# Maxima on rows of their own, shifted products of 128 rows, and unread products around the start of a softmax stage

## Chip, cores and metric

One Trainium2 chip, all 8 of its NeuronCores. Each core runs the same program on its own inputs: four cores share a batch, each core owns one quarter (512) of its batch's 2048 query rows. Nothing is exchanged between cores. The metric is the device time of the slowest core in microseconds (us).

Names used below: PE is TensorE (matrix products; PEld its weight loads), DVE or VectorE, ACT or ScalarE, POOL or GpSimd, SP or SyncE, which here only issues DMAs. PSUM is the memory that products write to; the SBUF holds operands.

## What is computed

A transformer block with a linear-attention half and a softmax-attention half with experts, cut to what matters:

```python
# first half, per batch: causal linear attention with state, then a feed-forward
x = x + linear_attention(layernorm(x, g1, b1), Wq, Wk, Wv, Wo)   # T = 2048, D = 256, H = 16 heads of 64
x = x + gelu(layernorm(x, g2, b2) @ Wf1) @ Wf2                    # 1024 hidden
x = layernorm(x_in + x)
# second half: softmax attention, 16 heads whose key width is only KPH = 8
scores = einsum('bhsk,bhtk->bhst', Q[..., :8], K) / sqrt(8)
attn = softmax(scores, axis=-1)                                   # over 2048 keys
ao = einsum('bhst,bhtv->bhsv', attn, V)                           # value width 8
mla_out = concat([ao, 0]) @ o_w + o_b
out = hs + 0.3 * moe(mla_out)                                     # 8 experts, two best, 256 -> 512 -> 256
return layernorm(x + out)
```

The softmax needs, for each query and head, the maximum of its 2048 scores before the exponentials.

## The kernel before

The program has three stages, each a block in which every engine has its own list of instructions. Between blocks all engines meet at a barrier. The tensors `ks`, `qs` and `v_all` are handed from the first stage to the second.

**Stage one** (`linear_attention_stage`) goes through the 2048 rows in four steps of 512 and produces the keys, the values and the core's own queries for the second half. Its last piece of work on PE comes after the loop over the steps: `own_queries_early()`, three unread products (`keep_busy(3)`, line 1005; they write the PSUM bank `A[0]`, which is overwritten afterwards), `turn_last()`, `own_queries()`, the last keys and `last_values()` (line 1030). Behind that, ScalarE and VectorE take the results, VectorE splits queries and keys into three bf16 parts each, and SP, ScalarE and POOL issue the DMAs that carry them into `qs` or out to scratch memory. SP's last issue is the store of the last values (line 274).

**Stage two** (`softmax_attention_stage`) computes scores from bf16 parts. For each head a stack of `STACK` = 72 rows (3 query parts by 3 key parts by 8) gives an f32-accurate score in one bf16 product. `ks` and `qs` have 128 partitions and room for four heads (`KEY_SETS`). A product reads partitions 0 to `ROWS` − 1 = 95. Partitions 64 to 95 are set beforehand on POOL (`clear_stacks`, lines 368 and 371): `ks` to −1 in every bf16 element, `qs` to 0; the stacks then overwrite partitions 0 to 71.

Each head's scores are computed twice:

- *raw* products (line 1543): 128 queries by 512 keys. Two of them fill one unit of 1024 keys in a PSUM pair of banks (`S1`, two of them), and one VectorE reduction (line 1436) takes its maximum. A head has 8 units, 16 raw products.
- When the head's 8 units are reduced, VectorE takes the larger halves (line 1444), POOL splits the maxima into three bf16 parts (lines 1393 to 1399), PE turns them (`turn_tops`, line 1554), VectorE copies them to `top_rows` (line 1450), and SP moves them by DMA to partitions 72 to 74 of the head's `qs` (`load_shift`, line 1327). There they meet the −1 of `ks`.
- *shifted* products (line 1573): 128 keys by 512 queries, minus the maximum. 16 per head. They alternate between the two banks `S2`; ScalarE takes the exponential (line 1520) into `pt`.
- `weigh` (line 1584, written `av` in the trace): `pt` times values, four products side by side per group of four shifted ones, 64 groups (quads) in all.

PE's order is written out by hand. It first issues `LEAD` = 26 raw products (13 units: all 8 of head 0 and 5 of head 1), with the turn of head 0's maxima behind the first unit of head 1. Then for every quad it interleaves four shifted products with four raw ones (five in every second quad, for the first 12 quads), followed by the `weigh` of the quad before. A raw unit waits until VectorE has taken the unit before last; a shifted product waits until ScalarE has taken the one before last.

At the end of stage two PE issues ten unread products (`keep_busy`, line 1625, in groups of 2, 4 and 4) between the last sums.

**Stage three** (`experts_stage`) computes the output projection, the routing and the experts. Its first PE work is line 1881, whose result ScalarE takes at line 1856.

Of the kernel before, what the change touches and what calls it, by code (L numbers as in the profile page):

```python
# [5 lines left out]
F32 = mybir.dt.float32  # L6
# [7 lines left out]
P = 128  # L14
# [93 lines left out]
def linear_attention_stage(nc, a, scratch, hand, ec):  # L108
# [6 lines left out]
    with ctx:  # L115
# [188 lines left out]
        def _(pool):  # L304
# [58 lines left out]
            def clear_stacks():  # L363

                pool.wait_ge(rstd_ready[2], STEPS - 1)
                pool.wait_ge(k_full, STEPS * PAIRS)
                for h in range(KEY_SETS):
                    pool.memset(ks[64:ROWS, h, :].bitcast(F32), TWO_MINUS_ONES).then_inc(hand.k_minus, 1)
                pool.wait_ge(hand.k_minus, KEY_SETS)
                pool.wait_ge(q_full, STEPS * PAIRS)  # L370
                pool.memset(qs[64:ROWS, :, :].bitcast(F32), 0.0).then_inc(hand.q_clear, 1)
                pool.wait_ge(hand.q_clear, 1)
                pool.memset(v_all[:, :, :, :], 1.0).then_inc(hand.v_set, 1)
                pool.wait_ge(hand.v_set, 1)
# [457 lines left out]
        def _(pe):  # L832
# [171 lines left out]

            def keep_busy(n):

                pe.wait_ge(hidden_ready, STEPS * FC)
                for _ in range(n):
                    pe.matmul(A[0][:, :], kw[:, 0, :], feat_own[:, 0, :], start=True, stop=True)

# [16 lines left out]
            def last_values():  # L1027
                for t in range(NT):
                    for c in range(DC):
                        last = pe.matmul(LAST_V[:, t * LAT:(t + 1) * LAT], feat3[:, c, t * P:(t + 1) * P], vw[:, c, :],  # L1030
                                         start=(c == 0), stop=(c == DC - 1))
                last.then_inc(v2_full, 1)
# [121 lines left out]
            own_queries_early()  # L1154
            keep_busy(3)
            turn_last()
            own_queries()
            project(A[0][:, :], lambda c: kw[:, c, :], lambda c: feat3[:, c, :], proj_full)
            last_values()


# [18 lines left out]

GROWTH = 6

TAIL = H * KEY_TILES - LEAD - GROWTH + PARTIALS

# [54 lines left out]
def softmax_attention_stage(nc, a, scratch, w1, w2, ec, hand):  # L1239
# [4 lines left out]
    with ctx:  # L1244
# [68 lines left out]
        def _(sp):  # L1313
# [10 lines left out]
            def load_shift(g):  # L1324

                sp.wait_ge(rows_ready, g + 1)
                sp.dma_start(qs[STACK:STACK + PARTS, g % KEY_SETS, :].rearrange("r (q s) -> r q s", s=P),
                             top_rows[:, g % 2, :]).then_inc(shift_ld[g % 2], 16)
# [197 lines left out]
        def _(pe):  # L1526
# [35 lines left out]
            def shifted(r):  # L1562
# [8 lines left out]
                elif r >= 2:  # L1571
                    pe.wait_ge(exp_done, r - 1)
                pe.matmul(score_bank(r), ks[0:ROWS, h % KEY_SETS, c * P:(c + 1) * P], qs[0:ROWS, h % KEY_SETS, :],  # L1573
                          start=True, stop=True).then_inc(shifted_full, 1)

            def weigh(k):
# [9 lines left out]
                last.then_inc(av_quad, 1)  # L1586

            for k in range(LEAD):
                raw_and_turn(k)
            for k in range(H * QUADS):  # L1590

# [32 lines left out]
            pe.matmul(SPREAD, heads[:, :], den[:, 0, :], start=True, stop=True).then_inc(den_spread, 1)  # L1624
            def keep_busy(n):

                pe.wait_ge(exp_done, H * KEY_TILES)
                for _ in range(n):
                    pe.matmul(S2[1][:, :], ks[0:ROWS, (H - 1) % KEY_SETS, 0:P], qs[0:ROWS, (H - 1) % KEY_SETS, :],
                              start=True, stop=True)  # L1630

            sum_last(0)
            weigh(H * QUADS - 1)
            keep_busy(2)
            sum_last(1)
            keep_busy(4)
            pe.wait_ge(last_ready, LATE_HEADS)
            for t in range(NT):
                last = pe.matmul(LAST_TURNED[:, t * P:(t + 1) * P], last_out[:, t, :], ec.ident[:, :], start=True, stop=True)
            last.then_inc(last_turned, 1)  # L1640
            keep_busy(4)

# [357 lines left out]
```

## Time and profile before

| | us |
|---|---|
| runs | 848.3, 867.32, 868.5 (median 867.32) |
| profiled execution | 850.34 |
| its span, slowest core (core 2) | 848.5 |
| its span, fastest core (core 6) | 842.8 |

| engine | busy us | share of span | instructions |
|---|---|---|---|
| PE | 799.5 | 94% | 5338 |
| PE weight loads | 565.6 | 67% | 5338 |
| VectorE | 505.7 | 60% | 955 |
| ScalarE | 357.9 | 42% | 606 |
| POOL | 166.3 | 20% | 249 |

The profile is of one execution and shows the slowest core unless another is named. Times of instructions are in microseconds from the start of that core's span. The page's slices cut the span into 40 equal parts; a digit is a busy share in tenths, and in the row PEclk it is the TensorE clock that was granted, as a share of full speed. In the timeline, neighbouring instructions of one kind are merged (x8 is eight of them), the first number is the start, the second the duration, and brackets hold the idle time before it and what ended that. The durations of matmuls include their latency, so the distance between two starts is the better measure of what one costs PE's queue.

### The profile page before, as it was taken

The page shows a single profiled execution, that of the slowest core. Times are in us where ns is not written, and L with a number is a line of the kernel's source. Part 1 is how long each engine was busy: PE and PEld are TensorE (multiplying, and loading weights), DVE is VectorE, ACT ScalarE, POOL GpSimd, SP SyncE. Part 2 cuts the span into 40 slices and gives each one's busy share as a digit, 9 for nine tenths or more (in the row PEclk, how much of TensorE's full clock was granted, in tenths as well). Part 3 has the DMA queues.
Part 4 walks back from the last instruction along what each step waited for, and adds up shares of the span by engine and source line. Part 5 has one row for each costly group of instructions (what it writes and reads, how often), then busy time and mean ns, then how long its engine had stood idle before and what let it go on. Part 6 is the DMA issues. An engine that isn't in the chain of part 4 may idle for free. (4 is left out here: it accounts for less than half of the span.)

```text
span 848.5 us, 13521 instructions; the slowest of 8 cores (842.8 to 848.5 us)
## 1 busy us (share of the span) xinstructions
PE 799.5 (94%) x5338; PEld 565.6 (67%) x5338; DVE 505.7 (60%) x955; ACT 357.9 (42%) x606; POOL 166.3 (20%) x249
## 2 busy tenths in 40 slices
PE   3999999999999999999999797898999999999897
PEld 2788878888879788888788683122222222389797
DVE  5643564554564554564543557877888887375455
ACT  2731144611263412264322221366777777642121
POOL 2551020003020000010300101046888001100001
PEclk9999999999999999999999999599999999999999
DMA  7410001002010000010000011233343110200000
GB/s 201 119 55 23 1 9 42 1 2 9 2 63 19 1 1 2 13 44 1 30 1 2 1 45 57 71 118 94 123 143 92 31 38 22 53 1 1 1 1 25
DMA packets 20733, 32.98 MB, mean 39 GB/s; under 512 B 7633, under 2 KB 13993, under 8 KB 20417
## 3 DMA queue, kind: packets, MB, share of 16 engines
q0 software_dynamic: 4832, 16.46, 6.8%
q1 hardware_dynamic: 14399, 15.31, 6.5%
q8 instruction: 42, 0.69, 0.3%
q10 hardware_dynamic: 1440, 0.36, 0.3%
q14 instruction: 20, 0.16, 0.1%
HBM read 27.43 MB, written 4.57 MB: 38 GB/s over the span
## 5 line engine op out<-in xcount | busy, mean ns | idle before, releaser
L1436 DVE TENSOR_REDUCE tops<-raw 128x1 f32<-128x1024 f32 x128 | 151.7, 1218 | 35.6 <-PE raw L1543 35.4
L1520 ACT ACTIVATE pt<-shifted 128x512 f32<-128x512 f32 x242 | 132.6, 598 | 44.9 <-PE shifted L1573 44.2
L1543 PE MATMUL raw<-ks,qs 96*128 96x512 bf16 x256 | 95.0, 413 | 11.0 <-PEq L115 4.2
L1573 PE MATMUL shifted<-qs,ks 96*128 96x512 bf16 x242 | 93.8, 394 | 1.8 <-DMA qs<-top_rows 1.1
L1573 PEld LDWEIGHTS shifted<-qs,ks 96*128 96x128 bf16 x242 | 23.0, 98 | 96.4 <-ACT pt L1520 72.0
L958 PE MATMUL num_den<-vt,work 128*128 128x65 f32 x512 | 71.2, 262 | 0.0
L1584 PE MATMUL av<-pt,v_all 128*9 128x512 f32 x512 | 67.8, 602 | 0.1
L958 PEld LDWEIGHTS num_den<-vt,work 128*128 128x128 f32 x512 | 67.3, 192 | 0.0
L848 PE MATMUL upd<-wo,work 128*128 128x256 f32 x256 | 58.0, 379 | 0.8 <-ACT work L771 0.8
L955 PE MATMUL num_den<-state,qT 128*128 128x130 f32 x256 | 55.4, 298 | 1.0 <-ACT work L790 1.0
L490 DVE TENSOR_TENSOR work<-kq,causal 128x512 f32<-128x512 f32 x64 | 41.1, 683 | 21.8 <-PE kq L919 21.8
L848 PEld LDWEIGHTS upd<-wo,work 128*128 128x128 f32 x256 | 47.6, 190 | 8.2 <-issue 1.4
L790 ACT ACTIVATE work<-turn 128x512 f32<-128x512 f32 x32 | 19.2, 599 | 79.7 <-PE turn L836 79.7
L890 PE MATMUL acc<-wv,feat_parts 128*128 128x512 f32 x192 | 51.3, 406 | 0.0
L855 PE MATMUL acc<-feat_parts,shared 128*128 128x512 f32 x180 | 48.6, 416 | 2.1 <-DVE feat_parts L435 2.1
L1543 PEld LDWEIGHTS raw<-ks,qs 96*128 96x128 bf16 x256 | 24.4, 100 | 38.5 <-DVE tops L1436 16.2
L1934 PE MATMUL h<-w,shared 128*128 128x256 f32 x384 | 47.7, 286 | 2.4 <-DVE moe L1801 2.4
L855 PE MATMUL kq<-feat_parts,shared 128*128 128x512 f32 x192 | 47.8, 398 | 2.0 <-DVE kT L479 2.0
L510 DVE TENSOR_SCALAR den<-num_den 128x8 f32<-128x8 f32 x32 | 5.3, 167 | 74.4 <-PE num_den L958 74.1
L1934 PEld LDWEIGHTS h<-w,shared 128*128 128x128 f32 x384 | 47.4, 194 | 3.2 <-DVE shared L1737 2.8
L323 POOL TENSOR_TENSOR rstd<-var_eps,minus_half 128x3 f32<-128x3 f32 (+1 forms) x10 | 7.5, 753 | 214.5 <-DVE var_eps L465 214.5
L766 ACT ACTIVATE vt<-acc 128x512 f32<-128x512 f32 x32 | 19.2, 599 | 72.0 <-PE acc L890 71.9
(243 smaller groups left out, 1386.2 us busy)
## 6 DMA issues: line engine op xcount, KB each, us to landing
w_in<-in_L_ffn_w POOLq DMA_DIRECT2D x16, 512.0 KB, 5.2
ks<-k_parts SPq DMA_DIRECT2D x12, 288.0 KB
x<-in_x POOLq DMA_DIRECT2D x4, 512.0 KB, 5.1
x<-in_L_attn_Wf POOLq DMA_DIRECT2D x4, 512.0 KB, 4.5
x_norm<-in_x POOLq DMA_DIRECT2D x3, 512.0 KB, 5.8
k_parts<-parts SPq DMA_DIRECT2D x12, 128.0 KB, 2.4
qs<-q_parts SPq DMA_DIRECT2D x15, 72.0 KB
kT<-in_L_attn_Wk SPq DMA_DIRECT2D x1, 1024.0 KB, 10.0
```

What stands on the lines that cost most here:

```text
L490: v.tensor_tensor(att[:, 8 * (q // 2) + q % 2:8 * (q // 2) + 8:2, :], KQ[q % 2][:, :].rearrange("p (h s) -> p h s", h=4), causal[:, :].rea ...
L848: last = pe.matmul(dst, lhs(c), rhs(c), start=(c == 0), stop=(c == chunks - 1))
L855: last = pe.matmul(dst, lhs(i, c), rhs(j, c), start=(k == 0), stop=(k == len(products) - 1))
L890: last = pe.matmul(A[half][:, :], feat_parts[:, i, c, ch * P:(ch + 1) * P], wv[:, j, c, half * 512:half * 512 + 512], start=(c == 0 and i ...
L955: pe.matmul(into, qT[:, pair, ch * P:(ch + 1) * P], state[:, pair, :, :].rearrange("p o w -> p (o w)"), start=True, stop=False)
L958: last = pe.matmul(into[:, o * (DH + 1):(o + 1) * (DH + 1)], att[:, 2 * pair + o, :], vt[:, 2 * pair + o, :], start=False, stop=(o == 1))
L1436: v.tensor_reduce(tops[:, g % 2, tile, half:half + 1], S1[u % 2][:, :], axis=AX.X, op=ALU.max)\
L1520: s.activation(pt[:, r % (2 * PARTIALS), :], score_bank(r), ACT.Exp, scale=KPH ** -0.5).then_inc(exp_done, 1)
L1543: last = pe.matmul(S1[unit % 2][:, part * 512:(part + 1) * 512], qs[0:ROWS, h % KEY_SETS, tile * P:(tile + 1) * P], ks[0:ROWS, h % KEY_SET ...
L1573: pe.matmul(score_bank(r), ks[0:ROWS, h % KEY_SETS, c * P:(c + 1) * P], qs[0:ROWS, h % KEY_SETS, :], start=True, stop=True).then_inc(shift ...
L1584: last = pe.matmul(AV[q * VM:q * VM + VW, :], v_all[:, quad * PARTIALS + q, h, :], pt[:, r % (2 * PARTIALS), :], start=(quad == 0), stop=( ...
L1934: last = pe.matmul(H2[t][:, 0:D], h1[:, e % 2, h, j, t * P:(t + 1) * P], w2[:, e, j // 2, w, (j % 2) * D:(j % 2 + 1) * D], start=(j == 0 a ...
```

## The change

Four things, with everything else left as it is:

1. The maxima go to partitions 96 to 98 of `qs` (`ROWS:ROWS + PARTS`) instead of 72 to 74. POOL sets partitions 64 to 127 of `ks` and `qs` instead of 64 to 95. Raw products still read partitions 0 to 95, and so read zeros of `qs` in 72 to 95 and no maxima. Shifted products now read all 128 partitions.
2. `keep_busy` of stage one takes its moving operand and its target. Six more unread products of it are issued behind `last_values()`, into the bank `U`.
3. `keep_busy` of stage two is moved ahead of the lead and takes the number of rows and the head. In the lead, behind every raw product with odd k from 3 on (12 places), `RAMP_FILL` = 1 unread product of 96 rows into `S2[1]` is issued.
4. The ten unread products at the end of stage two read 128 rows instead of 96.

```diff
@@ clear_stacks (POOL)
-                    pool.memset(ks[64:ROWS, h, :].bitcast(F32), TWO_MINUS_ONES).then_inc(hand.k_minus, 1)
+                    pool.memset(ks[64:P, h, :].bitcast(F32), TWO_MINUS_ONES).then_inc(hand.k_minus, 1)
...
-                pool.memset(qs[64:ROWS, :, :].bitcast(F32), 0.0).then_inc(hand.q_clear, 1)
+                pool.memset(qs[64:P, :, :].bitcast(F32), 0.0).then_inc(hand.q_clear, 1)
@@ stage one, PE
-            def keep_busy(n):
+            def keep_busy(n, moving, into):
 
                 pe.wait_ge(hidden_ready, STEPS * FC)
                 for _ in range(n):
-                    pe.matmul(A[0][:, :], kw[:, 0, :], feat_own[:, 0, :], start=True, stop=True)
+                    pe.matmul(into[:, :], kw[:, 0, :], moving[:, 0, :], start=True, stop=True)
...
-            keep_busy(3)
+            keep_busy(3, feat_own, A[0])
             turn_last()
             own_queries()
             project(A[0][:, :], lambda c: kw[:, c, :], lambda c: feat3[:, c, :], proj_full)
             last_values()
+            keep_busy(6, feat3, U)
@@ constants
 GROWTH = 6
+RAMP_FILL = 1
@@ load_shift (SP)
-                sp.dma_start(qs[STACK:STACK + PARTS, g % KEY_SETS, :].rearrange("r (q s) -> r q s", s=P),
+                sp.dma_start(qs[ROWS:ROWS + PARTS, g % KEY_SETS, :].rearrange("r (q s) -> r q s", s=P),
                              top_rows[:, g % 2, :]).then_inc(shift_ld[g % 2], 16)
@@ shifted (PE)
-                pe.matmul(score_bank(r), ks[0:ROWS, h % KEY_SETS, c * P:(c + 1) * P], qs[0:ROWS, h % KEY_SETS, :],
+                pe.matmul(score_bank(r), ks[:, h % KEY_SETS, c * P:(c + 1) * P], qs[:, h % KEY_SETS, :],
                           start=True, stop=True).then_inc(shifted_full, 1)
@@ stage two, PE
+            def keep_busy(n, rows, h):
+
+                for _ in range(n):
+                    pe.matmul(S2[1][:, :], ks[0:rows, h % KEY_SETS, 0:P], qs[0:rows, h % KEY_SETS, :], start=True, stop=True)
+
             for k in range(LEAD):
                 raw_and_turn(k)
+                if k % 2 and k >= 3:
+                    keep_busy(RAMP_FILL, ROWS, 0)
...
             sum_last(0)
             weigh(H * QUADS - 1)
-            keep_busy(2)
+            pe.wait_ge(exp_done, H * KEY_TILES)
+            keep_busy(2, P, H - 1)
             sum_last(1)
-            keep_busy(4)
+            keep_busy(4, P, H - 1)
             pe.wait_ge(last_ready, LATE_HEADS)
...
-            keep_busy(4)
+            keep_busy(4, P, H - 1)
```

## Rows read from the trace of the kernel before

**Rows 1.** The page's slices, busy tenths and granted clock.

```profile
PE   3999999999999999999999797898999999999897
PEclk9999999999999999999999999599999999999999
```

**Rows 2.** Cores view, fastest core: span, mean granted clock.

```profile
core 6: 842.8 us, clock 0.988
```

**Rows 3.** Stretches, core 2: length, busy PE, PEld, DVE, ACT, POOL; clock, DMA share, GB/s.

```profile
520.00:530.00 10.00, 5.16 (x25) 2.51 (x24) 7.88 (x13) 2.17 (x3) 2.66 (x6) 0.86 0.40 119
540.00:550.00 10.00, 9.65 (x22) 2.18 (x23) 8.50 (x9) 4.07 (x7) 0.00 (x0) 0.50 0.00 0
550.00:560.00 10.00, 9.55 (x44) 2.04 (x42) 6.37 (x7) 5.15 (x9) 2.26 (x6) 0.78 0.31 107
797.00:800.00 3.00, 2.95 (x14) 2.98 (x15) 0.90 (x3) 0.00 (x0) 0.00 (x0) 0.50 0.00 0
```

**Rows 4.** Stretches of core 6.

```profile
540.00:550.00 10.00, 8.72 (x30) 2.08 (x31) 8.70 (x9) 4.66 (x8) 1.05 (x5) 0.72 0.00 0
797.00:800.00 3.00, 3.00 (x22) 2.74 (x22) 0.97 (x2) 0.00 (x0) 0.00 (x0) 1.00 0.02 5
```

**Rows 5.** Timeline of core 2 around the end of stage one.

```profile
518.70 1.88 PE L848 MATMUL acc<-x_norm,kw 128*128 128x512 f32 x4
520.41 1.95 PE L1030 MATMUL num_den<-vw,x_norm 128*128 128x128 f32 x16
525.28 0.59 SPq L274 DMA_DIRECT2D v_scratch<-work  x1
526.58 1.39 PE L1543 MATMUL raw<-ks,qs 96*128 96x512 bf16 x4 [4.22 <-PEq L115]
527.53 0.84 SPq L1322 DMA_DIRECT2D ks<-k_parts  x1
```

**Rows 6.** Timeline of core 2 in the lead and behind it.

```profile
527.21 9.48 DVE L1436 TENSOR_REDUCE tops<-raw 128x1 f32<-128x1024 f32 x8 [0.25 <-PE raw L1543]
537.57 1.03 PE L1543 MATMUL raw<-ks,qs 96*128 96x512 bf16 x2 [2.14 <-DMA ks<-k_parts]
538.53 0.27 PE L1554 MATMUL spread_den<-identb,top_parts 128*12 128x128 bf16 x1
538.64 1.23 DVE L1436 TENSOR_REDUCE tops<-raw 128x1 f32<-128x1024 f32 x1 [1.75 <-PE raw L1543]
543.13 0.63 PE L1573 MATMUL shifted<-qs,ks 96*128 96x512 bf16 x1
543.98 0.63 PE L1573 MATMUL shifted<-qs,ks 96*128 96x512 bf16 x1
```

**Rows 7.** Timeline of core 2, later.

```profile
555.56 1.05 PE L1584 MATMUL av<-pt,v_all 128*9 128x512 f32 x8
743.68 0.69 ACT L1856 ACTIVATE mlaT<-h,ob 128x512 f32<-128x512 f32 x1 [5.38 <-PE h L1881]
797.05 3.29 PE L1934 MATMUL h<-w,shared 128*128 128x256 f32 x14 [2.39 <-DVE moe L1801]
```

**Rows 8.** Timeline of core 6.

```profile
542.26 0.63 PE L1573 MATMUL shifted<-qs,ks 96*128 96x512 bf16 x1
552.43 1.05 PE L1584 MATMUL av<-pt,v_all 128*9 128x512 f32 x8
739.64 0.69 ACT L1856 ACTIVATE mlaT<-h,ob 128x512 f32<-128x512 f32 x1 [5.38 <-PE h L1881]
792.99 4.23 PE L1934 MATMUL h<-w,shared 128*128 128x256 f32 x35 [2.39 <-DVE moe L1801]
```

**Rows 9.** Core 2: products of 8 and of 128 rows, and the memsets.

```profile
L1924 PE MATMUL h<-b,combT 8*128 8x256 f32 x8 | 2.0, 387 | 0.0
L848 PE MATMUL upd<-wo,work 128*128 128x256 f32 x256 | 58.0, 379 | 0.8 <-ACT work L771 0.8
L368 POOL MEMSET ks<- x4: 945/946/947, 406.5 to 409.2; 32x1024 f32 x4
```

More of the change, by code:

```diff
@@ L1624, in _ @@
             pe.matmul(SPREAD, heads[:, :], den[:, 0, :], start=True, stop=True).then_inc(den_spread, 1)
[L1625 to L1630, printed above, removed]
             sum_last(0)
             weigh(H * QUADS - 1)
-            keep_busy(2)
+            pe.wait_ge(exp_done, H * KEY_TILES)
+            keep_busy(2, P, H - 1)
             sum_last(1)
-            keep_busy(4)
+            keep_busy(4, P, H - 1)
             pe.wait_ge(last_ready, LATE_HEADS)
```

## The prediction

> **What bounds the kernel now.** I read the page's slices first, then cores, stretches around the one conspicuous digit, and finally the timeline there. In the slices [rows 1] PE is at 9 tenths nearly throughout, and its granted clock shows 9 in every slice but one, where it is 5. This is the slice in which the linear-attention stage hands over to the softmax stage. The cores view [rows 2] gives 842.8 us for the fastest core (6), where the slowest (2) has 848.5, so two cores of one execution can be compared. In stretches [rows 3], core 2's clock is 0.86 on average from 520 to 530, 0.50 from 540 to 550, 0.78 from 550 to 560; from the next slice of [rows 1] on it shows 9 again. If it fell and rose once, it was down from 530 − 2.8 = 527.2 to 550 + 4.4 = 554.4 (0.86 means half clock for 2.8 of 10 us, 0.78 for 4.4). PE is busy 9.65 of 10 us between 540 and 550, at half clock. Core 6 [rows 4] averages 0.72 between 540 and 550, half clock for 5.6 us, so it rose at 545.6. The level 0.50 is 1.2 GHz, 1.00 is 2.4 GHz. So the softmax loop is set by PE's in-order queue, and for some 27 us PE works through it at half speed; how much of that is on the path is the question.
>
> The timeline shows why the clock falls [rows 5]. PE's last work of the first stage is the 16 small products of `last_values`, starting at 520.41 and over at 522.36; the first raw product starts at 526.58, after 4.22 us in which PE did nothing. What holds the stages' common barrier is SP, whose last store is issued at 525.28 and takes 0.59, to 525.87; PE follows 0.71 later.
>
> In the lead (26 raw products ahead of the first shifted one) PE is not the bound, even at half clock [rows 6]. VectorE takes its first eight maxima back to back in 9.48 us from 527.21, 1.185 each, and then waits 1.75 us: raw products of head 1 wait for the DMA of its keys and run at 537.57. The first shifted product runs at 543.13. From there PE's queue decides. Core 2 reaches its second group of `av` products at 555.56 [rows 7], 12.43 us after its first shifted product. On core 6, whose clock came back early in that loop, the same distance is 552.43 − 542.26 = 10.17 [rows 8].
>
> **The change, part by part.**
> *Rows 72–74 to rows 96–98, 128-row shifted products.* The same number of DMAs with the same bytes, to other partitions; 256 shifted products with the same 512 columns. The trace has no bf16 product of 128 rows by 512 columns, so I bound it. Below: nothing, since an f32 product of 8 rows by 256 columns has a mean of 387 ns and one of 128 rows by 256 columns 379, 16 times the rows in the same time [rows 9]. Above: in proportion to rows. At half clock neighbouring bf16 products start (543.98 − 543.13) / 2 = 0.425 us apart, since one raw product lies between those two shifted ones [rows 6], so at full clock 0.21; 128/96 would add 0.071 × 256 = 18.1 us. I take zero, as the 8-row product is the row that differs from its partner in rows alone. The five memsets of POOL (0.95 us each [rows 9]) cover 64 partitions instead of 32. They run near 410 us, more than 100 us ahead of the handover. Were they twice as long, 4.7 us, they would still be hidden there, since nothing behind them on POOL is needed before the feed-forward part; without that cover the price would be those 4.7 us. Raw products now meet zeros where the maxima of an older head stood: the same instructions, no time.
>
> *Six unread products at the end of the first stage.* A product of 512 f32 columns shows as two matmuls. Four of them (two products, line 848) start at 518.70 and give way to line 1030 at 520.41, so a product costs 1.71 / 2 = 0.855 us, and six 5.13 us [rows 5]. They begin at about 522.3, end at about 527.4, and nothing but the barrier is behind them. If the barrier waits for PE to be empty, the first raw product starts between 527.7 and 528.1 (0.26 to 0.71 us behind), 1.1 to 1.5 us later than now. If it does not, raw products merely queue and start 0.9 later. I take 1.5. Queued behind the barrier are SP's key loads, POOL's value load, VectorE and ScalarE. SP's first key load waits for a store until 527.53 anyway, so the key DMAs move by only about 0.4.
>
> What of the 1.5 reaches the end? VectorE's eight maxima then run from about 528.7 (raw products at full clock give back 0.2) to 538.2. Head 1's keys land about 0.4 later than now, at 537.9, and the ninth maximum starts at about 538.5; now it is 538.64 [rows 6]. The 1.75 us wait for the keys is the cover that absorbs the delay. Next late is the turning of the first maxima. PE turns them 538.53 − 536.69 = 1.84 us after the eighth maximum ends, and would do so at 540.0, which holds back PE's next raw products by about a microsecond and VectorE's tenth maximum by some 0.4. After that, raw products and filler at full clock save about 0.2 at the first shifted product. Net: +0.2 (bounds −0.5 where keys come early, +1.7 where none is absorbed).
>
> *Twelve unread products in the lead* (k = 3, 5 … 25, one behind each pair). At full clock each takes 0.21, three products 0.64 in VectorE's 1.185 us rhythm: hidden. At half clock three take 1.28, 0.1 more than VectorE needs: 12 × 0.1 + 0.43 for the last = up to 1.6 us if the clock is down.
>
> *The clock.* Now it falls after PE stood 4.2 us. With the six products PE would stand under 1 us at that place, and later at most about 1.3 us for keys and 1.0 for the turned maxima, with a pair plus filler every 1.185. In stage three PE stands 2.39 us on core 2 before 797.05 [rows 7], and the clock is 0.50 from 797 to 800 [rows 3]. On core 6 it stands the same 2.39 us before 792.99 [rows 8], and the clock stays 1.00 [rows 4]. A standstill of 2.4 us can go either way, so I take those of 1.3 for safe. I take full clock through the handover. Its worth: core 6 got its clock back 545.6 − 542.26 = 3.3 us after its first shifted product, core 2 only 554.4 − 543.13 = 11.3 us after. Core 6 gained 12.43 − 10.17 = 2.26 us for those 8.0 us of clock, 0.28 per us. The 3.3 us that core 6 still ran slowly are worth another 0.9. Together 3.2 us. It is kept to the end: from first shifted product to the first ScalarE work of stage three, core 2 takes 743.68 − 543.13 = 200.55 and core 6 739.64 − 542.26 = 197.38, less by 3.2, so none of the 2.26 is lost on the way [rows 7, 8].
>
> The Trainium skill, "TensorE: Matmul & The Clock Gate", Part 1, says the throttled state is the default and that sustained matmul activity releases it. By that rule core 2, with PE busy 9.65 of 10 us, should have been back at full clock before 550, the loop would have nothing to win, and the sum would be the lead's +0.2 alone, 850.5. The row says otherwise (0.50 for that whole stretch [rows 3]), so the rule gets no chance of its own here and the sum goes by the row.
>
> *Ten unread products at the end of the softmax stage* keep number and columns: 0.
>
> **Sum.** −3.2 + 0.2 = −3.0 us. The profiled execution took 850.34 us (span 848.5, 1.9 around it): 847.3. The three runs shown are 848.3, 867.32 (their median) and 868.5. The profiled execution stands 2 us above the lowest and 17 below the median, and nothing in its trace explains the higher two.
>
> **Rivals.**
> (A) The forecast: clock stays up, 847.3. For it: the gap of 4.22 us was the only long one there.
> (B) Clock up, and in addition the brief fall in stage three is missed on the slowest core. From ScalarE's first work of stage three to the end core 2 takes 848.5 − 743.68 = 104.8, core 6 842.8 − 739.64 = 103.2 [rows 2, 7, 8]: another −1.6, 845.7. Where that gap falls shifts with everything before it; some other core probably keeps it.
> (C) The clock falls after all, at the wait for head 1's keys, and returns at some point in the loop because the shifted products keep PE fuller. Gain 1 to 2 us instead of 3.2, about 849.0. For it: two standstills close together at 537 to 540.
> (D) The other side: the six products hold the barrier and the clock falls as before, through the whole handover. Then +1.5 with none absorbed (the keys' cover is used up by the filler, which at half clock outlasts VectorE by 0.1 per pair), hence 850.34 + 1.5 = 851.8, up to 853.5 with all the filler's 1.6. It decides from the point where unread products do not count in keeping the clock up. Against it: f32 products of 512 columns from 518.70 on are of the same kind, and by the 0.86 the clock was still full over them [rows 3, 5].
> (E) 128 rows cost in proportion: 847.3 + 18.1 = 865.4. Against it the 8-row product.
>
> **How the numbers follow.** A 0.48, B 0.10, C 0.20, D 0.15, E 0.03, the rest (a wait I don't see, either sign) 0.04. The predicted time is A's, 847.3. A to D span 845.7 to 853.5. Runs of one and the same program, however, lie between 848.3 and 868.5, 20 us apart. The range takes that in: low 843 (B's gain of 4.6 taken from the lowest run gives 843.7), high 868 (E's 865.4; the higher two runs with a gain between 0 and 3). The likeliest case by itself, against the profiled execution, is 845.5 to 849. A measurement of this kernel tells about 2% from no change, 17 us: only E comes near. Faster by over 2% 0.02, within 2% 0.94, slower by over 2% 0.04.
>
> **What would show it.** Right: granted clock 1.00 from 520 to 560 on most cores; first raw product about 1.5 us after where it is now; ninth maximum within half a microsecond of 538.6; first shifted product to second `av` group in about 9.2 us; shifted products with the same mean at full clock as raw ones. Wrong: 0.50 in any stretch between 525 and 555; a first shifted product more than 1 us later; shifted products longer than raw ones; or a later wait (keys, VectorE) that eats the 3 us before stage three begins.

## The result

| | kernel before | changed kernel |
|---|---|---|
| median of 34 runs, us | 867.53 | 864.17 |
| lowest and highest | 848.3, 972.89 | 846.36, 971.03 |
| ratio, with 95% interval | | 0.9973 (0.9961 to 0.9986) |

Both programs have runs of 846 to 855 us (11 of the 34 before, 16 of the 34 changed) and runs from 863 us up in which some cores, 0 to 3 in the profiled execution of the changed kernel, are granted less clock over long stretches; the ratio and the times below compare runs of the first kind, and the profile is read on cores 4 to 7. The change is a gain of 0.27%, about 2.3 us of 849. That is less than the 2% that count as more than no change, and it lies near the 3.0 us of the prediction's sum. The predicted 847.3, however, was meant for a run like the profiled one (850.34). The median of the changed kernel is 864.17, inside the range and 17 us above the forecast.

The cores view (span, mean granted clock) of the changed kernel:

```profile
core 0: 937.7 us, clock 0.847
core 4: 845.7 us, clock 0.988
core 6: 843.6 us, clock 0.996
```

Stretches of core 4 (length, busy PE, PEld, DVE, ACT, POOL, then the clock, DMA share and GB/s), to be held against [rows 3]:

```profile
520.00:530.00 10.00, 8.77 (x35) 4.21 (x34) 6.42 (x11) 2.14 (x3) 2.29 (x6) 1.00 0.45 124
530.00:540.00 10.00, 7.99 (x22) 2.28 (x22) 8.93 (x10) 1.91 (x1) 0.77 (x4) 0.60 0.49 145
540.00:550.00 10.00, 8.98 (x28) 2.93 (x27) 8.71 (x9) 3.96 (x7) 0.04 (x1) 0.72 0.00 0
```

and of core 6, against [rows 4]:

```profile
520.00:530.00 10.00, 8.46 (x33) 3.81 (x31) 6.46 (x11) 1.73 (x3) 2.08 (x5) 1.00 0.52 145
530.00:540.00 10.00, 6.64 (x25) 1.93 (x25) 9.18 (x10) 1.91 (x1) 0.77 (x4) 0.96 0.36 124
540.00:550.00 10.00, 9.23 (x32) 2.59 (x31) 8.59 (x9) 4.46 (x8) 0.57 (x3) 0.70 0.01 2
```

The clock no longer falls where the stages meet: it is 1.00 up to 530. But it does fall. On core 4 it is down from 532 to 545.6, inside the lead; on core 6 from 539.2 to 546.1, at the end of the lead and the start of the loop. Before, it was down for 27 us on seven cores of eight. The two falls start in different places. On core 4 nothing longer than 0.67 us stands ahead of it; PE does a pair of raw products and one unread one, and stands 0.3 to 0.4 us:

```profile
529.27 0.60 PE L1545 MATMUL raw<-ks,qs 96*128 96x512 bf16 x2 [0.67 <-DVE tops L1438]
530.41 0.61 PE L1545 MATMUL raw<-ks,qs 96*128 96x512 bf16 x2 [0.31 <-DVE tops L1438]
531.63 0.72 PE L1545 MATMUL raw<-ks,qs 96*128 96x512 bf16 x2 [0.40 <-DVE tops L1438]
```

On core 6 PE stands 1.71 us, until it can turn the first maxima, and the clock falls 1.2 us after that:

```profile
538.04 0.22 PE L1556 MATMUL spread_den<-identb,top_parts 128*12 128x128 bf16 x1 [1.71 <-POOL top_parts L1401]
```

The timeline of core 6 of the changed kernel shows the cost at the barrier and what follows, against [rows 5] to [rows 8]:

```profile
519.30 1.95 PE L1030 MATMUL num_den<-vw,x_norm 128*128 128x128 f32 x16
521.08 5.32 PE L1009 MATMUL upd<-x_norm,kw 128*128 128x512 f32 x12
527.58 9.14 DVE L1438 TENSOR_REDUCE tops<-raw 128x1 f32<-128x1024 f32 x8 [0.25 <-PE raw L1545]
536.84 1.22 DVE L1438 TENSOR_REDUCE tops<-raw 128x1 f32<-128x1024 f32 x1
543.54 0.60 ACT L1522 ACTIVATE pt<-shifted 128x512 f32<-128x512 f32 x1 [8.75 <-PE shifted L1575]
552.94 1.05 PE L1586 MATMUL av<-pt,v_all 128*9 128x512 f32 x8
740.19 0.69 ACT L1859 ACTIVATE mlaT<-h,ob 128x512 f32<-128x512 f32 x1 [5.38 <-PE h L1884]
```

These rows give the ruler for all that follows. **T1** goes from the start of the last products (line 1030) to the first raw product, **T2** from there to ScalarE's first exponential, **T3** from there to the second `av` group, and **hand-over** is their sum. "Rest" goes from there to ScalarE's first work of stage three (`mlaT`). Means over the eight cores of one profile (four for the first row of the changed kernel). "Cores" is the mean span of a core over the timed runs, less that of the kernel before on the same chip.

| kernel | T1 | T2 | T3 | hand-over | rest | cores | ratio (95%) |
|---|---|---|---|---|---|---|---|
| before | 6.18 | 17.22 | 11.41 | 34.82 | 187.6 | | |
| changed | 7.66 | 16.99 | 9.06 | 33.71 | 187.7 | | 0.9973 (0.9961–0.9986) |
| changed, again (e9) | 7.66 | 17.69 | 8.56 | 33.91 | 187.9 | −0.9 | 0.9983 (0.9972–0.9994) |
| e1 no products at the end of stage one | 6.18 | 17.86 | 8.85 | 32.89 | 187.7 | −1.8 | 0.9951 (0.9934–0.9968) |
| e2 none in the lead | 7.66 | 16.62 | 9.22 | 33.50 | 187.8 | −0.8 | 0.9969 (0.9957–0.9982) |
| e3 shifted products of 96 rows | 7.66 | 16.89 | 8.86 | 33.40 | 187.6 | −1.1 | 0.9974 (0.9959–0.9989) |
| e4 two per pair in the lead | 7.66 | 17.32 | 8.53 | 33.51 | 187.6 | −1.4 | 0.9955 (0.9940–0.9969) |
| e5 only the 128 rows | 6.18 | 17.07 | 9.34 | 32.58 | 188.0 | −0.8 | 0.9983 (0.9969–0.9997) |
| e7 only one per pair in the lead | 6.18 | 17.93 | 9.54 | 33.65 | 188.4 | −0.6 | 0.9990 (0.9969–1.0011) |
| e6 four at the end instead of six | 6.19 | 17.43 | 8.88 | 32.50 | 187.7 | −2.6 | 0.9975 (0.9952–0.9998) |
| e8 thin places filled | 6.21 | 16.59 | 8.66 | 31.46 | 187.9 | −2.5 | 0.9966 (0.9953–0.9980) |
| e10 = e8, again | 6.19 | 16.48 | 8.66 | 31.33 | 187.7 | −2.5 | 0.9964 (0.9951–0.9977) |
| e11 = e8 with 96 rows | 6.18 | 16.78 | 8.65 | 31.61 | 188.6 | −2.5 | 0.9976 (0.9955–0.9997) |
| e12 = e8 without the nine extra | 6.19 | 16.69 | 8.59 | 31.47 | 187.3 | −2.1 | 0.9971 (0.9959–0.9983) |

Runs e5 to e8 were made on a chip on which the kernel before too took 864.3 us; they are compared with it there, but their T1 to T3 are held against the one profile of before, which is of another chip. Intervals of the ratio are 1 to 2 us wide on each side of the mean, so single parts are told apart by T1 to T3, not by the ratio. The same program profiled twice differs by 0.2 (changed, e9) and 0.1 (e8, e10) in its hand-over, and by up to 0.7 in T2. The ruler agrees with the cores' mean within 0.3 us for e9, e1, e3, e4 and e6: the hand-over of e9 is 0.9 shorter than before, and its cores are 0.9 faster. Elsewhere it promises more than the timed runs give: 2.2 against 0.8 for e5, 3.2 to 3.5 against 2.1 to 2.5 for e8 and e10 to e12, and about half a microsecond too much for e2 and e7.

The timed runs also list the mean granted clock of each core, and 2 × (1 − clock) × span is the time that a core spent at half clock, if nothing else lowers it. On the two chips of e1 to e4 and of e9 to e12 this mean is 30 us before, 19 in e2, 18 in e1, 12 in e9 and 12 in e3, and 6 to 8 in e4, e10, e11 and e12. It is not the same as time lost: e1 has 18 us at half clock and faster cores than e9 with 12, since half clock in the lead is mostly hidden behind VectorE.

### The profile page after: what moved, and what is told of

It is laid out like the page before. It is cut to its first block and busy times, and to the rows that moved or that the text cites. A ratio compares the mean times of both kernels' runs of the same rounds, so it can differ in the third digit from the quotient of the medians.

```text
span 937.7 us, 13569 instructions; the slowest of 8 cores (843.6 to 937.7 us)
## 1 busy us (share of the span) xinstructions
PE 898.8 (96%) x5362; PEld 642.4 (69%) x5362; DVE 507.2 (54%) x955; ACT 361.4 (39%) x606; POOL 166.0 (18%) x249
## 5 line engine op out<-in xcount | busy, mean ns | idle before, releaser
L1575 PE MATMUL shifted<-qs,ks 128*128 128x512 bf16 x242 | 98.7, 413 | 0.7 <-ACT pt L1522 0.6
L1575 PEld LDWEIGHTS shifted<-qs,ks 128*128 128x128 bf16 x242 | 23.2, 99 | 94.4 <-ACT pt L1522 71.0
L958 PE MATMUL num_den<-vt,work 128*128 128x65 f32 x512 | 82.1, 291 | 0.0
L958 PEld LDWEIGHTS num_den<-vt,work 128*128 128x128 f32 x512 | 79.7, 223 | 0.0
L1586 PE MATMUL av<-pt,v_all 128*9 128x512 f32 x512 | 73.1, 645 | 0.1
L848 PE MATMUL upd<-wo,work 128*128 128x256 f32 x256 | 70.1, 437 | 0.8 <-ACT work L771 0.8
L955 PE MATMUL num_den<-state,qT 128*128 128x130 f32 x256 | 63.6, 335 | 0.4
L848 PEld LDWEIGHTS upd<-wo,work 128*128 128x128 f32 x256 | 55.8, 223 | 11.8 <-issue 1.8
L890 PE MATMUL acc<-wv,feat_parts 128*128 128x512 f32 x192 | 57.6, 446 | 0.0
L855 PE MATMUL kq<-feat_parts,shared 128*128 128x512 f32 x192 | 53.3, 434 | 1.1 <-DVE kT L479 1.1
L1545 PEld LDWEIGHTS raw<-ks,qs 96*128 96x128 bf16 x256 | 26.1, 104 | 34.7 <-issue 13.7
```

Source lines behind the costliest of these rows:

```text
L848: last = pe.matmul(dst, lhs(c), rhs(c), start=(c == 0), stop=(c == chunks - 1))
L855: last = pe.matmul(dst, lhs(i, c), rhs(j, c), start=(k == 0), stop=(k == len(products) - 1))
L890: last = pe.matmul(A[half][:, :], feat_parts[:, i, c, ch * P:(ch + 1) * P], wv[:, j, c, half * 512:half * 512 + 512], start=(c == 0 and i ...
L955: pe.matmul(into, qT[:, pair, ch * P:(ch + 1) * P], state[:, pair, :, :].rearrange("p o w -> p (o w)"), start=True, stop=False)
L958: last = pe.matmul(into[:, o * (DH + 1):(o + 1) * (DH + 1)], att[:, 2 * pair + o, :], vt[:, 2 * pair + o, :], start=False, stop=(o == 1))
L1545: last = pe.matmul(S1[unit % 2][:, part * 512:(part + 1) * 512], qs[0:ROWS, h % KEY_SETS, tile * P:(tile + 1) * P], ks[0:ROWS, h % KEY_SET ...
```

## The experiments

Theory 1, drawn from the profile of the changed kernel: PE's late arrival at the barrier costs 1.48 us; the clock in the lead falls where PE does little, not only where it stands still; and either the 128 rows or the filler brings it back earlier. Its rivals stand in each expectation.

### Taking one part away: e1, e2, e3

```diff
 # e1
-            keep_busy(6, feat3, U)
 # e2
-RAMP_FILL = 1
+RAMP_FILL = 0
```

> The changed kernel without the six unread products at the end of stage one; everything else as changed. Theory 1 (the clock in the lead goes by how much PE does per unit, and the 128-row shifted products bring it back sooner): the first raw product is again 6.2 us behind the start of the last values' last products (7.66 in the changed kernel), the clock is at 0.50 from about 527 as before, the lead is slowed by the filler at half clock (first raw product to first exponential about 18 us against 17.04 before), and from there to the second av group takes 9.5 to 10 us against 11.68. Sum about 1 us under the kernel before, about 1 above the changed one. Theory 2 (the six products do all the good): the second av group is as late as before, 11.7 us behind the first exponential, and the kernel is 0 to 1 us above the kernel before.

> The changed kernel without the twelve unread products in the lead. Theory 1: with raw products alone in the lead the clock falls in its first 5 us, at about 530, on all cores; VectorE still sets the lead (first raw product to first exponential about 16.8 us), and the 128-row products bring the clock back in the loop (first exponential to second av group 9.5 to 10). Time about equal to the changed kernel, within 0.5 us. Theory 2 (the twelve products are what holds the clock): the clock falls as in theory 1 but comes back as late as before (11.7 us), 2 us above the changed kernel.

```diff
 # e3, in all five places that the change touches; the filler of the lead streams keys
-  ks[:, h % KEY_SETS, c * P:(c + 1) * P], qs[:, h % KEY_SETS, :]
+  ks[0:ROWS, h % KEY_SETS, c * P:(c + 1) * P], qs[0:ROWS, h % KEY_SETS, :]
-  qs[ROWS:ROWS + PARTS, ...
+  qs[STACK:STACK + PARTS, ...
-                    keep_busy(RAMP_FILL, ROWS, 0)
+                    for _ in range(RAMP_FILL):
+                        pe.matmul(S2[1][:, :], ks[0:ROWS, 0, 0:P], ks[0:ROWS, 0, 512:1024], start=True, stop=True)
```

> The changed kernel with the maxima back on partitions 72 to 74 and shifted products of 96 rows; the six products at the end of stage one and the twelve in the lead stay (the twelve stream keys instead of queries, 96 rows as before). Theory 1: the clock falls in the lead as in the changed kernel and, once down, comes back only with the av products, so first exponential to second av group is 11 to 11.7 us; time 2 us above the changed kernel, level with the kernel before. Rival: the number of rows does nothing to the clock, only the unread products do; then 8.4 to 9.5 us as in the changed kernel, and the same time as it.

Measured: e1 has the fastest cores of the three (−1.8). I had expected it about 1 us above the changed kernel, and it came out about 1 us below. T1 is back at 6.18, the clock is down at the start of the lead (core 2 of e1: mean 0.78 from 520 to 530), and the filler brings it back within 7 to 10 us. Core 2 is the one core on which it then stays up:

```profile
520.00:530.00 10.00, 5.74 (x25) 2.69 (x24) 7.49 (x12) 2.09 (x3) 2.24 (x6) 0.78 0.47 130
530.00:540.00 10.00, 7.11 (x25) 2.01 (x22) 9.06 (x11) 1.91 (x1) 0.78 (x4) 0.88 0.49 139
540.00:550.00 10.00, 8.46 (x38) 2.25 (x38) 8.85 (x9) 5.48 (x10) 2.26 (x6) 1.00 0.02 5
```

On the other seven cores the clock falls again between 536 and 540, about where PE waits for the turn of the first maxima, and is back by 541 to 547; T3 is 8.85 on the mean, not the 9.5 to 10 that I expected. So the six products give nothing that the filler does not give, at least not for what they cost. Without the filler (e2) the clock falls at 530 to 534 on all cores and returns by 548; T3 is 9.22, so the rows bring it back without the filler too, as theory 1 said and its rival (11.7) did not. e3 went against theory 1. I had expected 11 to 11.7 with 96 rows; seven cores have 8.2 to 8.9, and only core 7 has 11.67. Its stretches show the state of before, PE busy 9.96 of 10 us at half clock:

```profile
530.00:540.00 10.00, 6.29 (x24) 1.96 (x25) 9.18 (x11) 1.91 (x1) 0.77 (x4) 0.94 0.34 111
540.00:550.00 10.00, 9.96 (x27) 2.59 (x28) 7.91 (x8) 4.39 (x8) 0.90 (x5) 0.50 0.01 2
```

With 96 rows the return is possible but can fail. In e2 the clock was back before the second `av` group on every core. In the timed runs e3 can't be told from the changed kernel at all: the ratios are 0.9974 and 0.9973, and e3 and e9 both have 12 us at half clock. Beside the filler, then, the 128 rows have no worth that these runs show. One more thing differs in e3: its filler streams keys where that of the changed kernel streams queries, so the two are not apart in the rows alone.

### One part alone: e5, e7

e5 is the kernel before plus the rows, e7 the kernel before plus the twelve products in the lead.

```diff
 # e5, against the changed kernel
-            keep_busy(6, feat3, U)
-RAMP_FILL = 1
+RAMP_FILL = 0
 # e7, against e3
-            keep_busy(6, feat3, U)
```

> The kernel before with only the maxima moved and the shifted products at 128 rows; no unread products at the end of stage one nor in the lead. Theory 1 (the rows bring the clock back in the loop by themselves, and the six products only cost their 1.48 us at the barrier): last values to first raw product 6.2, clock at 0.50 from about 525 to about 543, first raw product to first exponential 17.0, from there to the second av group 9.2; 2.1 us under the kernel before, 0.3 to 0.5 under the changed kernel. Rival (the rows do nothing without a warm start or the filler): second av group at 11.4 to 11.7, level with the kernel before.

> The kernel before with only the twelve unread products in the lead (96 rows, streaming keys); shifted products of 96 rows, nothing at the end of stage one. Theory 1: the filler brings the clock back inside the lead (it did so when only the six end products were missing), first raw product to first exponential about 17.5 to 18, second av group 8.2 to 9 behind it on most cores, 11.7 on those where the clock falls again at the wait for keys. About 1.5 to 2 us under the kernel before. Rival: with 96 rows everywhere the clock comes back only with the av products: 18 and 11.5, 1 us over the kernel before.

The rows alone take T3 from 11.41 to 9.34 and change nothing ahead of it: 2.2 us off the hand-over, twice what the whole change brings there. In e5's core 3, the clock averages 0.80 from 550 to 560, half clock for 4.0 us, so it is back at 554.0. Stretches of that core:

```profile
540.00:550.00 10.00, 7.54 (x18) 1.27 (x16) 8.91 (x10) 1.91 (x1) 0.77 (x4) 0.50 0.28 81
550.00:560.00 10.00, 9.14 (x35) 2.37 (x33) 8.05 (x9) 6.27 (x11) 2.25 (x6) 0.80 0.08 22
```

Its timeline shows where the second `av` group starts, which ends the hand-over:

```profile
560.18 1.05 PE L1585 MATMUL av<-pt,v_all 128*9 128x512 f32 x8
```

The timed runs show less of it (cores −0.8). Their mean clocks give 3.9 us less at half clock than the kernel before has on that chip, not 7; at the prediction's 0.28 us per microsecond of clock that is an estimate of 1.1 us. The profiled execution was a good one, or the kernel before does better on this chip than in its one profile; there is no profile of it there. The filler alone (e7) gains 1.2: T3 is 8.2 to 9.4 on six cores and 11.7 on two, and T2 is 0.7 longer, since three products at half clock outlast VectorE. By the cores' mean (−0.8 and −0.6) and by the ratios, e5 and e7 can't be told apart.

### The barrier: e6

```diff
-            keep_busy(6, feat3, U)
+            keep_busy(4, feat3, U)
```

> The changed kernel with four unread products at the end of stage one instead of six. They end at about 525.7, before SP's last issue at 525.9. Theory 1 (what the six cost is PE's late arrival at the barrier): last values to first raw product is back at 6.2 to 6.3 us instead of 7.66, PE stands about 0.9 us and the clock still does not fall at the hand-over; the wait for head 1's keys is longer by 1 us instead, so the clock falls there as often. 0.5 to 1.5 us under the changed kernel. Rival: the barrier is not what costs; then 7.66 stays or the time is the changed kernel's within 0.3 us.

T1 is 6.19. The timeline of e6's core 0 shows the last products and a first raw product with 0.79 us of idle time instead of 4.22, and its stretches from 520 to 540 are at full clock:

```profile
523.45 1.95 PE L1030 MATMUL num_den<-vw,x_norm 128*128 128x128 f32 x16
529.63 1.02 PE L1545 MATMUL raw<-ks,qs 96*128 96x512 bf16 x4 [0.79 <-PEq L115]
```

```profile
520.00:530.00 10.00, 9.21 (x34) 4.88 (x35) 6.75 (x11) 2.04 (x3) 2.10 (x5) 1.00 0.35 102
530.00:540.00 10.00, 6.39 (x25) 1.59 (x22) 9.71 (x11) 2.74 (x3) 0.81 (x3) 1.00 0.49 164
```

Four products keep the clock as six do at that place and end before SP arrives. The 1.48 us are all PE's lateness. The cores are 2.6 us faster than before, as much as in e8 (below) on the same chip, though this mean rests on three runs.

### Filling the thin places: e4, e8, and e9 to e12 on one chip

```diff
 # e4
-RAMP_FILL = 1
+RAMP_FILL = 2
 # e8 and e10, against the changed kernel (e12 has the first two edits only)
-            keep_busy(6, feat3, U)
+            keep_busy(4, feat3, U)
-RAMP_FILL = 1
+RAMP_FILL = 2
             for k in range(LEAD):
-                raw_and_turn(k)
+                raw(k)
                 if k % 2 and k >= 3:
-                    keep_busy(RAMP_FILL, ROWS, 0)
+                    keep_busy(RAMP_FILL + {RAWS - 1: 6, RAWS + 1: 3}.get(k, 0), ROWS, 0)
+                if k == TG * RAWS + 2 * after(0) - 1:
+                    turn_tops(0)
```

> The changed kernel with two unread products behind each pair in the lead instead of one. Theory 1: PE now does 4 x 0.21 = 0.86 us in each 1.185 us of VectorE, the clock stays at 1.00 through the lead on most cores, first raw product to first exponential 16.6 and from there to the second av group about 8.4; 0.5 to 1 us under the changed kernel. Rival: the clock falls at the wait for head 1's keys all the same; then four products at half clock take 1.7 us against VectorE's 1.185 and the lead is several us longer, 2 to 4 us above the changed kernel.

> Four unread products at the end of stage one, two behind each pair in the lead, and six more ahead of the wait for head 1's keys and three more ahead of the turn of the first maxima. Theory 1: PE's thin places in the lead are what lets the clock fall; with them filled the clock stays at 1.00 from stage one into the loop on most cores, last values to first raw product is 6.2, first raw product to first exponential 16.6 to 17, second av group 8.6 behind it; 3 to 4 us under the kernel before, as the prediction summed it. Rival: the clock falls all the same, and at half clock four to ten products per pair hold back VectorE: the first exponential is 19 us or more behind the first raw product and the time is level with the changed kernel or above it.

> The changed kernel itself, beside the variants below on one chip. Last products of stage one to the second av group 33.7 us against 34.8 before; 1 to 2.5 us under the kernel before.

> The kernel with four products at the end of stage one, two behind each pair of the lead, and nine more at the two thin places, a second time. Theory 1 (thin places let the clock fall, PE's late arrival at the barrier costs 1.48): the clock stays at 1.00 through the hand-over again, 31.5 us from the last products to the second av group, 3 to 3.5 us under the kernel before and 1.5 to 2.5 under the changed one. Rival (the first look was lucky in where the clock's fall could come): 32.5 or more on several cores, level with the changed kernel minus 1.

> The kernel with all the thin places filled, but with the maxima back on partitions 72 to 74 and shifted products of 96 rows. Theory 1 (the 128 rows only help to bring a fallen clock back; a clock that has not fallen needs nothing): as the 128-row version, 31.5 us, clock at 1.00. Rival (96 rows are too little to hold the clock in the loop or the lead): the clock falls on some cores at or after the first shifted products, and 33 us or more.

> As the filled version with 128 rows but without the nine extra products at the wait for head 1's keys and at the turn of the first maxima: four at the end of stage one, two behind each pair. Theory 1: the clock falls there, near 537 to 541, on several of the eight cores, and these take 18.5 us from the first raw product to the first exponential against 16.1 on the others; mean 32.3 us from last products to second av group. Rival: the regular filler is enough, the clock falls on one core or none and the time is that of the filled version.

e4 splits in two. On four cores the clock never falls in the hand-over, and T2 is 16.0 to 16.2. On the other four it falls at 536 to 538; there T2 is 17.2 to 19.4. I had expected a fall, if any, at the wait for head 1's keys. It comes where PE stands 1.71 us for the turn of the first maxima, and such a wait decides nothing by itself: on core 4 the clock fell behind it, on core 7 it stayed up.

```profile
536.14 0.27 PE L1556 MATMUL spread_den<-identb,top_parts 128*12 128x128 bf16 x1 [1.71 <-POOL top_parts L1401]
...
535.74 0.22 PE L1556 MATMUL spread_den<-identb,top_parts 128*12 128x128 bf16 x1 [1.72 <-POOL top_parts L1401]
```

Stretches of core 0 and of core 4 of e4, from 530 to 540:

```profile
530.00:540.00 10.00, 7.63 (x32) 2.42 (x31) 9.04 (x11) 1.91 (x1) 0.78 (x4) 1.00 0.51 149
...
530.00:540.00 10.00, 7.90 (x26) 2.48 (x25) 7.58 (x10) 1.92 (x1) 0.77 (x4) 0.81 0.20 64
```

How many unread products stand behind each pair decides whether the clock falls early in the lead, in its first 8.5 us, ahead of those waits. With none (e2) it falls there on all eight cores, with one of 96 rows that streams queries (changed, e9, e6) on 12 of 20, on four of them around a wait for keys of 0.8 to 2.0 us, with two and nothing else (e4, e12) on none of 16, three of which had such a wait of 1.1 to 1.6 us.

In e8 the clock did not fall to half on any of the eight cores between the last products and the second `av` group (two had 0.81 for some 4 us), in e10 on one (core 2, for 3.4 us), behind a wait of 1.63 us for keys of head 0:

```profile
532.32 0.60 PE L1545 MATMUL raw<-ks,qs 96*128 96x512 bf16 x2 [1.63 <-DMA ks<-k_parts]
```

Stretches of core 0 of e10:

```profile
520.00:530.00 10.00, 8.45 (x30) 2.90 (x28) 8.00 (x10) 1.49 (x2) 1.19 (x4) 1.00 0.64 198
530.00:540.00 10.00, 9.70 (x43) 3.59 (x42) 9.23 (x11) 2.10 (x2) 0.77 (x4) 1.00 0.24 70
540.00:550.00 10.00, 8.70 (x44) 2.14 (x42) 7.99 (x9) 6.65 (x13) 2.25 (x6) 1.00 0.23 84
```

The timeline of the same core has the four marks of the ruler, 31 us from the first to the last:

```profile
517.80 1.95 PE L1030 MATMUL num_den<-vw,x_norm 128*128 128x128 f32 x16
523.98 1.02 PE L1545 MATMUL raw<-ks,qs 96*128 96x512 bf16 x4 [0.80 <-PEq L115]
539.82 1.08 ACT L1522 ACTIVATE pt<-shifted 128x512 f32<-128x512 f32 x2 [5.68 <-PE shifted L1575]
548.48 1.05 PE L1586 MATMUL av<-pt,v_all 128*9 128x512 f32 x8
```

The hand-over takes 31.3 us against 34.8 before, so 3.5 us less, and a core is 2.5 us faster. By the ratio, 0.9964 against 0.9983 of the changed kernel on the same chip, e10 gains about twice as much; the intervals overlap at 0.9972 to 0.9977, so this rests on the ruler and the cores' mean. Ratios of different chips should not be held against each other: that of e1 is the lowest of all, but on its chip the slowest core of the kernel before took 1.3 us more than on the chip of e9 to e12. e12 shows that the nine extra products bring little on average: the clock falls at 539 on two cores of eight, behind a wait for the turn of the maxima, and the mean is 31.47, against 32.3 expected. Its core 2 has a T2 of 17.2 at full clock, as cores of e8 and e10 have: this is the landing of keys, not the clock (PE waits 1.61 us for them there). e11, with 96 rows and a filler that streams keys, has the same hand-over (31.61) and the same cores' mean (−2.5) as e10. The clock fell on two of its cores, each time behind a wait for keys of 1.45 or 1.98 us, as on core 2 of e10. So the rows do nothing for the hand-over where the clock stays up. The slowest cores of its runs are another matter, for which see the last section.

## Why the prediction was right or wrong

**The clock stays up through the handover (A): wrong.** The failed step is "A standstill of 2.4 us can go either way, so I take those of 1.3 for safe". I looked for gaps, and the gap at the barrier was indeed cured. But on core 4 of the changed kernel the clock fell at 532, where its longest standstill had been 0.67 us: PE was doing three products of 0.21 us per 1.185, in between it stood. A thin rhythm lets the clock fall as a gap does, and the counts by filler (8 of 8, 12 of 20, none of 16) bear it out. The text had this number (0.64 in 1.185) and used it only to show that the filler is hidden. The gaps were mis-sized as well: "1.0 for the turned maxima" measured 1.3 to 1.7 in the changed kernel, and in e4 a standstill of 1.7 went either way, so 1.3 had no ground to be called safe. What happened is close to rival C (849.0 forecast, chance 0.20), but the late fall comes at the turn of the maxima and not, as C has it, at the keys, and on core 4 it comes in the rhythm.

**The barrier costs 1.5: right.** 7.66 − 6.18 = 1.48 on cores 4 to 7 and on all eight of e9, and e6 takes it back.

**"Net: +0.2" for the lead: wrong in size.** On the two cores where the clock stayed up until the end of the lead (5 and 6), T1 + T2 is 24.2 against 23.4 before, +0.8; over all four it is +1.25. The cover, core 2's wait of 1.75 us for keys, is peculiar to core 2. Other cores of the kernel before, ninth maximum of core 4 and of core 3:

```profile
536.89 1.22 DVE L1436 TENSOR_REDUCE tops<-raw 128x1 f32<-128x1024 f32 x1 [0.97 <-PE raw L1543]
...
536.46 1.22 DVE L1436 TENSOR_REDUCE tops<-raw 128x1 f32<-128x1024 f32 x1
```

Core 3 has no wait at all, and neither have 1, 5 and 7; on 0 and 6 it is 0.24 and 0.56. I had read the cover on one core; it should have been read on all.

**The worth of the clock, 3.2: right to a few tenths.** With the clock up throughout, T3 is 8.66 (e8, e10), against 11.68 on the seven slow cores of before (11.41 is the mean with core 6): 3.0. "It is kept to the end" holds: the rest is 187.3 to 188.6 in every kernel.

**128 rows cost nothing: right.** At full clock, core 6 of the changed kernel, products of 128 and of 96 rows start 0.22 us apart in either order:

```profile
599.94 0.39 PE L1575 MATMUL shifted<-qs,ks 128*128 128x512 bf16 x1
600.17 0.38 PE L1545 MATMUL raw<-ks,qs 96*128 96x512 bf16 x1
600.39 0.38 PE L1575 MATMUL shifted<-qs,ks 128*128 128x512 bf16 x1
600.61 0.38 PE L1545 MATMUL raw<-ks,qs 96*128 96x512 bf16 x1
```

What the prediction missed is that they can do something else. In e5's profile the rows alone are worth 2.2 us of hand-over, by bringing the clock back 7 us sooner (0.8 us by the cores of the timed runs); beside the filler e3 shows no worth in them; the prediction gave them no term and only a half sentence in rival C. As PE is equally busy with either, the prediction's quantity, busy time, could not have told it.

**The filler at half clock costs up to 1.6: right.** T2 is 17.9 on core 4 of the changed kernel and 17.9 to 18.1 on four cores of e9, all at half clock from early in the lead to its end. Without filler, at half clock from 530 to 534 on (e2), it is 16.4 to 17.1. That is 1.3 us on the means (17.9 and 16.6). At the earlier T1 the filler costs 0.9 (e7 against e5).

**Stage three's brief fall, 1.6: about right.** Over all profiles it is 104.8 from `mlaT` to the end with it and 103.3 without, 1.5. It comes and goes from core to core in every kernel.

**The sum, −3.0: the size came out, by another sum.** In terms of the hand-over the changed kernel has +1.48 at the barrier, about −0.2 in T2 and −2.35 in T3 (4 cores), −1.1 together; its cores are 0.9 faster. The ratio's −2.3 us for the slowest core is more than that and I can't break up the difference. The repetition on another chip (e9) gave 0.9983, −1.4. That the total came near the 3.0 is luck: the clock was down on every core for part of the hand-over, and the lead cost more than was forecast.

**The level of 847.3: wrong base.** "The profiled execution took 850.34 us (span 848.5, 1.9 around it): 847.3" takes the 3.0 us off the profiled execution, while the median of the three runs shown was 867.32 and that of 34 is 867.53. The text saw the two higher runs, and put them into the range but not into the forecast. Read against the median, 847.3 says −2.3%, and the measured change is −0.27%.

**The Trainium skill**, "TensorE: Matmul & The Clock Gate", Part 1, says that activity releases the throttle. The traces agree where the filler or the 128 rows brought the clock back. By busy time alone the rule would not tell the kernels apart: on core 7 of e3, PE busy for 9.96 of 10 us, all its score products of 96 rows, stayed at 0.50, while the other seven cores of e3 came back with the same rows; in e5, where the shifted products have 128 rows, a busy share of 9.14 of 10 us went with the return. Whether it is the rows as such, or what is in them, was not tried: e5 also takes the maxima out of the rows that raw products read.

## What to carry to other kernels

Where a clock is to be held up, look at how densely the engine works in each stretch, and not only at its longest gap; in a stretch set by another engine, the filler must fill the rhythm and, as far as it can, the waits. Clock that is down while another engine sets the pace costs little, so count what it costs before filling. Filler ahead of a barrier should end before the slowest engine arrives: here four products were free and six cost 1.48 us. A product that used more rows at no cost in time brought the clock back in one kernel (e5), as filler did in others (e1, e7); which of them is worth more the timed runs do not show. A cover read on one core must be looked up on the others.

## What was not expected

At the end of stage two, the clock fell on 3 of 32 cores in the profiles of kernels with 96-row shifted products (before, e3, e7, e11), each time near 730 to 746, and on none of 76 with 128 rows. The three are one core of e7 and two of e11; before and e3 have none in 16. Core 4 of e11: the clock is at half for 13.7 us, and the rest is 192.7 instead of 187.7, 5 us. The last stretch of stage two on that core of e11:

```profile
730.00:744.00 14.00, 13.70 (x42) 5.77 (x42) 2.35 (x8) 1.28 (x2) 0.00 (x0) 0.51 0.00 0
```

and the same stretch on core 4 of e10, where PE is as busy, with twice the products:

```profile
730.00:744.00 14.00, 13.37 (x84) 8.10 (x78) 4.85 (x13) 3.20 (x7) 1.60 (x2) 1.00 0.00 0
```

A core that much later would make a run of 852 to 854. One run of e11 took 852.91, and the mean clock of its slowest core is 0.986, where most of e11's cores have 0.996 to 0.998; the runs of e10 stop at 847.48. So e11's slowest core is 1.2 us slower on average than e10's (848.1 against 846.9), at the same cores' mean. This is all that the 128 rows may be worth where the lead is filled, and three falls are too few to show it.

The kernel before has such late runs too: 5 of its 37 comparable runs that were timed with e1 to e4 and e9 to e12 lie above 851.6 (851.71 to 853.83), while the highest of the changed kernel is 849.26. But the mean clock of the slowest core in these five is 0.978 to 0.980, against the usual 0.982. That is 3 to 7 us more at half clock, by the formula above, and not 13.7. What makes these runs late, and with it why the slowest core gains more than the mean core, stays open.
